# Vision tower, last block: normalization on ScalarE, small steps on GpSimd, gated rows from PSUM, mixing behind the transposes

### What does this kernel compute?

```python
def _L1_ffn_ref(x, base_w, base_b, lora_A, lora_B, router_w, router_b):
    result = jnp.einsum('bsd,od->bso', x, base_w) + base_b
    logits = jnp.einsum('bsd,ed->bse', x, router_w) + router_b
    gating = jax.nn.softmax(logits, axis=-1).astype(jnp.bfloat16)      # 8 experts
    mid = jnp.einsum('bsd,dr->bsr', x, lora_A)                         # rank 8
    lora_out = jnp.einsum('bsr,erd,bse->bsd', mid, lora_B, gating.astype(jnp.float32))
    return result + lora_out * SCALING
...
h = h + _L1_attn_ref(_layernorm(h, axis=-1), ...)
h = h + _L1_ffn_ref(_layernorm(h, axis=-1), ...)
```

### What was edited?

ScalarE forms the normalized rows as `residual * rstd + shift`, with `shift = -mean * rstd`. GpSimd adds eps, takes the root, makes `shift` in two steps, and negates the softmax's maximum. The mid rows are read from PSUM where the gated rows are made, and their scale goes into the gates. `mix` of a tile waits for the gated rows of the tile before; on TensorE it stands behind both transposes. The lists of VectorE, ScalarE and GpSimd are put in another order, with other lags.

```diff
-    c.power = sb("power_h", [P, 1])
+    c.power = sb("power_h", [P, 4])
...
-        pool.memset(c.power[:, :], -0.5)
+        for n, value in enumerate((EPS, -0.5, -1.0, -1.0 / WS)):
+            pool.memset(c.power[:, n:n + 1], value)
...
             def inverse_root(t, s):
-                pool.wait_ge(eps_added, t + 1)
+                pool.wait_ge(h_known, t + 1)
                 if later(t):
                     pool.wait_ge(x3_made, t - 1)
-                pool.tensor_tensor(rstd[:, s:s + 1], var_eps[:, s:s + 1], power[:, :], ALU.pow).then_inc(rstd_made, 1)
-
-            skewed(pool, TILES, (0, inverse_root))
+                pool.tensor_tensor(var_eps[:, s:s + 1], mean_var[:, s, 1:2], power[:, 0:1], ALU.add).then_inc(eps_added, 1)
+                pool.wait_ge(eps_added, t + 1)
+                pool.tensor_tensor(rstd[:, s:s + 1], var_eps[:, s:s + 1], power[:, 1:2], ALU.pow).then_inc(rstd_made, 1)
+                pool.wait_ge(rstd_made, t + 1)
+                pool.tensor_tensor(product[:, s:s + 1], mean_var[:, s, 0:1], rstd[:, s:s + 1], ALU.mult).then_inc(product_made, 1)
+                pool.wait_ge(product_made, t + 1)
+                pool.tensor_tensor(shift[:, s:s + 1], product[:, s:s + 1], power[:, 2:3], ALU.mult).then_inc(shift_made, 1)
+
+            def negate_top(t, s):
+                pool.wait_ge(top_found, t + 1)
+                if later(t):
+                    pool.wait_ge(exp_made, t - 1)
+                pool.tensor_tensor(neg_top[:, s:s + 1], top[:, s:s + 1], power[:, 3:4], ALU.mult).then_inc(top_negated, 1)
+
+            skewed(pool, TILES, (2, inverse_root), (5, negate_top))
...
-            skewed(act, TILES, (5, turned_hi), (0, add_bias), (6, gated_to_hi), (5, exp))
+            def norm(t, s):
+                wait_apart(act, shift_made, t + 1, passed)
+                if later(t):
+                    act.wait_ge(turned, t - 1)
+                act.activation(x3[:, s:s + 1, :], residual[:, bass.ds(t, 1), :], ACT.Identity, bias=shift[:, s:s + 1],
+                               scale=rstd[:, s:s + 1]).then_inc(x3_made, 1)
+
+            skewed(act, TILES, (3, norm), (5, turned_hi), (0, add_bias), (6, gated_to_hi), (5, exp))
...
-            def plus_eps(t, s):
...
-            def norm(t, s):
...
-            def negate_top(t, s):
...
-            def keep_mid(t, s):
...
-                dve.tensor_scalar(gates[:, s, :], exps[:, s, :], inv[:, s:s + 1], None, ALU.mult).then_inc(gates_made, 1)
+                dve.tensor_scalar(gates[:, s, :], exps[:, s, :], inv[:, s:s + 1], 1.0 / WS, ALU.mult, ALU.mult).then_inc(gates_made, 1)
...
-                dve.wait_ge(mid_made, t + 1)
...
-                                  mid[:, s, None, :].to_broadcast([P, GATED, RANK]), ALU.mult).then_inc(gated_made, 1)
+                                  ps_m[:, s, None, 0:RANK].to_broadcast([P, GATED, RANK]), ALU.mult).then_inc(gated_made, 1)
...
-            skewed(dve, TILES, (6, invert_sum), (4, norm), (6, make_gates), (2, add_x), (6, keep_mid), (5, turned_lo),
-                   (6, gate), (2, h_stats), (7, finish), (5, highest), (2, h_mean_var), (5, negate_top), (2, plus_eps),
-                   (6, gated_to_lo))
+            skewed(dve, TILES, (6, invert_sum), (2, add_x), (6, make_gates), (2, h_stats), (6, gate), (5, turned_lo), (7, finish),
+                   (2, h_mean_var), (5, highest), (6, gated_to_lo))
...
-                    pe.wait_ge(mid_made, t - 1)
+                    pe.wait_ge(gated_made, t)
...
-            skewed(pe, TILES, (7, add_lora), (6, base), (5, mix), (6, turn_gated), (0, turn_back), (4, turn))
+            skewed(pe, TILES, (7, add_lora), (6, base), (0, turn_back), (4, turn), (5, mix), (6, turn_gated))
```

More of the change, by code:

```diff
@@ L2012, in final_block @@
         rstd = sb("rstd_h", [P, 2])
+        product = sb("mean_times_rstd_h", [P, 2])
+        shift = sb("shift_h", [P, 2])
         x3 = sb("x3", [P, 2, D])
@@ L2020, in final_block @@
         gates = sb("gates", [P, 2, GATED], mybir.dt.bfloat16)
-        mid = sb("mid", [P, 2, RANK])
         gated_pair = sb("gated_pair", [P, 2, 2, P], F16)
@@ L2034, in final_block @@
         top_found, top_negated, exp_made = sem("top_found"), sem("top_negated"), sem("h_exp_made")
-        mid_made, inv_made, gates_made, gated_made = sem("mid_made"), sem("inv_made"), sem("gates_made"), sem("gated_made")
+        shift_made, product_made = sem("h_shift_made"), sem("h_product_made")
+        inv_made, gates_made, gated_made = sem("inv_made"), sem("gates_made"), sem("gated_made")
         gated_turned, gated_hi, gated_split = sem("gated_turned"), sem("gated_hi"), sem("gated_split")
```

### Where does the old version spend its time?

How to read it: one execution, slowest core, us unless ns; L and a number is a source line. 1 busy time by engine, 2 the same in 40 slices (tenths; PEclk the granted TensorE clock), 3 DMA queues, 4 the chain that set the end, 5 groups by cost and what they waited for, 6 DMA issues and landing times. The chain is left out here.

```text
span 1969.9 us, 69664 instructions
## 1 busy us (share of the span) xinstructions
PE 1764.7 (90%) x29661; PEld 1141.2 (58%) x29662; DVE 1200.9 (61%) x2455; ACT 1108.4 (56%) x2012; POOL 1034.4 (53%) x792
## 2 busy tenths in 40 slices
PE   7799967599999932999999999999999999999967
PEld 6567656487888820455555555555555555555544
DVE  6587745555555467565656656666566565665568
ACT  6576633345444323566666666666666666665444
POOL 5333345200000045677777777777777777777511
PEclk9899955699999965999999999999999999999989
DMA  5395021322222132100000000000000000000001
GB/s 177 113 403 201 2 76 70 132 91 85 85 85 86 45 105 68 36 30 3 30 3 30 3 30 6 27 29 3 30 3 30 3 30 3 30 3 3 3 20 47
DMA packets 45607, 111.09 MB, mean 56 GB/s; under 512 B 6606, under 2 KB 23892, under 8 KB 43286
## 3 DMA queue, kind: packets, MB, share of 16 engines
q1 hardware_dynamic: 40596, 94.24, 13.5%
q0 software_dynamic: 4736, 12.85, 1.9%
q10 hardware_dynamic: 4, 0.00, 0.0%
HBM read 58.37 MB, written 48.69 MB: 54 GB/s over the span
## 5 line engine op out<-in xcount | busy, mean ns | idle before, releaser
L1849 PE MATMUL ps_kv<-layer_w_pair,pair 128*128 128x512 f16 x2304 | 546.1, 380 | 0.0
L1779 DVE SCALAR_TENSOR_TENSOR kv<-ps_kv,kv_b 128x512 f32<-128x512 f32 x384 | 265.6, 692 | 380.0 <-PE ps_kv L1849 363.5
L1676 POOL TENSOR_TENSOR kv_pair<-kv,kv_pair 128x1024 f16<-128x1024 f32 x192 | 409.7, 2134 | 136.5 <-ACT kv_pair L1717 136.5
L1849 PEld LDWEIGHTS ps_kv<-layer_w_pair,pair 128*128 128x128 f16 x2304 | 209.4, 98 | 227.0 <-issue 0.6
L1717 ACT ACTIVATE kv_pair<-kv 128x1024 f16<-128x1024 f32 x192 | 200.9, 1047 | 128.7 <-DVE kv L1779 128.7
L1687 POOL TENSOR_TENSOR outer_pair<-outer,outer_pair 128x1024 f16<-128x1024 f32 x96 | 204.8, 2134 | 128.1 <-ACT outer_pair L1747 128.1
L1747 ACT ACTIVATE outer_pair<-outer 128x1024 f16<-128x1024 f32 x96 | 101.5, 1057 | 229.2 <-DVE outer L1798 229.2
L137 PE MATMUL ps_q_or_x<-pair,layer_w_pair 128*128 128x392 f16 x1152 | 213.6, 334 | 7.2 <-PEq L1374 7.2
L137 PE MATMUL ps_q_or_x<-y_pair,layer_w_pair 128*128 128x392 f16 x1152 | 208.7, 331 | 1.2 <-DVE state L1806 1.2
L1414 POOL MEMSET ident_f<- 128x128 f32 x1 | 0.2, 204 | 341.1 <-POOLq L1186 341.1
L137 PEld LDWEIGHTS ps_q_or_x<-pair,layer_w_pair 128*128 128x128 f16 x1152 | 111.1, 97 | 102.5 <-DVE layer_w_pair L1553 7.6
(11 more groups left out here) (271 smaller groups left out, 2913.1 us busy)
## 6 DMA issues: line engine op xcount, KB each, us to landing
queue<-zeros SPq DMA_DIRECT2D x53, 512.0 KB, 5.8
patches<-in_patches_dram SPq DMA_DIRECT2D x25, 384.0 KB, 3.1
layer_w_raw<-in_qkv_w_dram SPq DMA_DIRECT2D x12, 768.0 KB, 4.2
expert_w_raw<-in_in_w_dram SPq DMA_DIRECT2D x8, 1024.0 KB, 4.9
expert_w_raw<-in_out_w_dram SPq DMA_DIRECT2D x8, 1024.0 KB, 7.2
x_tile<-queue SPq DMA_DIRECT2D x28, 256.0 KB, 2.7
answers<-y_tile SPq DMA_DIRECT2D x27, 256.0 KB, 2.1
answers<-zeros SPq DMA_DIRECT2D x8, 512.0 KB, 6.2
```

Source lines behind the costliest of these rows:

```text
L1676: pool.tensor_tensor(kv_pair[:, parity, j, LO], kv[:, j], kv_pair[:, parity, j, HI], ALU.subtract).then_inc(kv_split, 1)
L1779: dve.scalar_tensor_tensor(kv[:, j, p % BATCH, :], ps_kv[:, p % 2, :], 1.0 / WS, kv_b[:, s, :], ALU.mult, ALU.add).then_inc(kv_copied, 1)
L1849: mm = pe.matmul(ps_kv[:, p % 2, :], x, w_qkv[:, b, m, D:3 * D], start=(n == 0), stop=(n == len(terms) - 1))
```

### What were the times without the change?

| | us |
|---|---|
| median of 3 runs | 1976.21 (1975.58 to 1980.29) |
| the profiled execution's own time | 1971.68 |
| its span in the profile | 1969.9 |
| VectorE busy, 1930 to 1950 | 18.11 of 20 |
| TensorE busy, 1930 to 1950 | 15.01 of 20 |
| ScalarE busy, 1930 to 1950 | 10.46 of 20 |
| GpSimd busy, 1930 to 1950 | 3.99 of 20 |

### What was expected?

A ring of waits through VectorE, GpSimd and the exponential was taken to bound the last block: 2.05 + 1.95 + 0.65 = 4.65 us, 1.6 more per tile in some 22 steps, about 35 us; forecast 2011 us, range 1995 to 2026.

### What happened to the run time?

The kernel now needs 1.4% more time.

| | before | changed |
|---|---|---|
| median of 4 runs, us | 1975.89 (1974.00 to 1980.29) | 2004.91 (2001.72 to 2008.88) |
| ratio to before, 95% interval | 1 | 1.0145 [1.0125, 1.0164] |
| profiled execution's own time, us | 1971.68 | 2003.12 |
| its span, us | 1969.9 | 2001.4 |
| mean distance from one reciprocal to the next, us | 3.08 | 4.24 |

The change makes the kernel 29 us slower. The last row is the pace of a tile in the middle of the last block: the mean of the sixth to the seventeenth of the 24 distances between the starts of the softmax's reciprocal on VectorE.

What follows compares the result with a forecast made beforehand.

Steps and rivals of the forecast that it cites:

- The ring binds, not any engine's load: Last block: a closed round of waits through GpSimd, exponential and VectorE sets the tile time, 4.65 us against VectorE's 2.4.
- The negation behind the root closes the ring: GpSimd negates the maximum only behind the root's four operations; the exponential, and through it VectorE's next step, waits for that.
- Size of the ring: Last block, one round through VectorE, GpSimd and the exponential: 4.65 us, 1.6 more per tile.
- VectorE's part: VectorE from reciprocal to the aggregation's end, without normalization, mid copy and maximum: 2.05 us, where it took 2.54.
- GpSimd's part: GpSimd's start, power, four small operations and three waits for its own results: about 1.95 us.
- The single operations: GpSimd, an operation on one column, extrapolated from 64 and 196 columns: about 0.2 us each.
- a wait for its own result: GpSimd, each operation waiting for the one before: 0.1 to 0.2 us, three such waits.
- From the negation's end to the reciprocal: Exponential on ScalarE, accumulator and the way to VectorE's reciprocal: about 0.65 us.
- How often it binds: The round of waits sets the tile time in some 22 of the 32 steps: about 35 us.
- The matmul reordering decides nothing: TensorE's new order lies inside the round of waits and does not set the time; no size given.
- By VectorE's load alone a tile would fall to about 2.4 us: Last block: with four of VectorE's fourteen operations taken away, its load alone would allow about 2.4 us, from 3.06.

### Why was the prediction right, and where its sizes were off?

The main cause of the 29 us is a ring through GpSimd. Before, GpSimd took the power alone; the change gives it four small operations per tile (eps, power, two multiplications), each waiting for the one before, and the negation of the softmax's maximum behind them in the same list. The exponential waits for the negation, VectorE's next step begins by waiting for the exponential, and that step's aggregation starts GpSimd's four operations again. The ring took 4.18 us in one tile of the trace, and the pace, the mean time from tile to tile in the middle of the block, went from 3.08 to 4.24 us.

- **The ring binds, not any engine's load: right.** The prediction set the time by the way round, not by VectorE's work. With one of GpSimd's four operations left out the pace fell from 4.24 to 3.96, all of that operation and its wait, though GpSimd was idle 2.7 us per tile. With the negation put first and the normalization one step later, all work staying where it was, the pace fell to 3.39 and the time to 1987.74 us, ratio to before 1.0064.
- **The negation behind the root closes the ring: right for the changed kernel, but half of the cause.** The prediction named one exit of GpSimd's chain, the negation. With the negation put first alone, the kernel took 2015.85 us, more than the changed one: the normalization, first in ScalarE's list, then waited 1.2 us per tile for the root's shift. With the normalization one step later alone nothing moved (pace 4.27). Only both together opened the ring.
- **Size of the ring: 4.65 forecast, 4.18 measured.** VectorE's part was forecast at 2.05 and took 2.08 (reciprocal at 1947.02 to the aggregation's end at 1949.10). GpSimd's part was forecast at 1.95 and took 1.68. The single operations were right (0.19 for 0.2), but a wait for its own result cost 0.08 and not 0.15, there are three of them, and the negation followed without any. From the negation's end to the reciprocal 0.65 was forecast and 0.42 measured: the prediction took 0.36 from the accumulator's read to the reciprocal from one tile of the kernel before, and in the changed kernel these starts lie 0.22 apart (1946.80 and 1947.02).
- **How often it binds: 22 steps forecast.** The 35 us came from 1.6 us more in 22 steps. Measured were 24.8 us more over the 24 distances between reciprocals, short at the end (the last three are 2.3 to 2.5), and 2.8 us more ahead of the first. The forecast of 2011 us was 6 us above the measured 2004.91. The ring's size alone would have put it some 10 us too high (22 steps at 1.6 in place of 1.16 us); the 2.8 us ahead of the first reciprocal, which the prediction did not count, gave part of that back, and to that extent the closeness is luck.
- **"The matmul reordering decides nothing": right for the changed kernel.** With mixing put back ahead of the transposes on TensorE the pace was 4.23. It stops being right once GpSimd's ring is cut: on top of the negation put first and the later normalization the same edit brought the pace from 3.39 to 3.12 and the time from 1987.74 to 1976.54 us.
- **"By VectorE's load alone a tile would fall to about 2.4 us": the load was right, the tile was never seen.** With the negation first, the normalization one step later and TensorE's order of before all together, VectorE was busy 15.88 of 20 us against 18.11 before, about 2.48 per tile of 3.12, and the kernel took 1976.54 us, 0.1% more than before (ratio 1.0011 [1.0001, 1.0021]). VectorE was the busiest engine of the block, but taking work from it did not pay. By that run's trace another ring holds the pace: mixing waits for VectorE's low part, the maximum for mixing, the exponential for GpSimd's negation, VectorE's next step for the exponential. No run took this ring apart. The Trainium skill (Perfetto Trace Analysis, section Identifying the Most-Contended Engine) advises to optimize the engine of highest occupancy first; for lowering that engine's load the trace of this block does not bear that out, since its busy time came down by 2.2 of 20 us and the time did not.

### What carries over to other kernels?

In a software pipeline where every engine takes its list in order, count not only each engine's work per step but every ring that leads from an operation through other engines back to the same operation one step later; its length is a floor of the step however idle its engines are. A short operation that others wait for does not belong behind a chain of dependent operations on an engine that is otherwise idle: either put it ahead or give the chain's result a step more, and look for every exit of the chain, since opening one alone only moves the wait. When an engine near the limit is to be relieved, work out the next ring first; here, with the ring through GpSimd opened and TensorE's order put back, the next one stood at 3.12 us, where the kernel before had 3.08.

### What did the runs show of the hardware?

TensorE's granted clock went with the pace. Between 1930 and 1950 it was 1.00 in the kernels with a pace of 3.08 to 3.39 us, 0.91 with one of GpSimd's operations left out (3.96), 0.83, 0.74 and 0.67 in the three kernels at 4.23 to 4.27 (0.74 is the changed one), and 0.51 with the negation put first alone (4.91). In the changed kernel it changed from tile to tile: 0.50 from 1933 to 1941, 1.00 from 1946 to 1954. Six matmuls of the base product took 1.49 us in the first stretch (1939.17) and 0.82 in the second (1946.63). The Trainium skill (TensorE: Matmul & The Clock Gate, section What's actually happening) gives the clock two levels, 1.2 and 2.4 GHz; the 0.50 and the 1.00 of these stretches agree, and 0.74 is a mean over both.

What TensorE did more of in the changed kernel was wait: 0.7 to 0.8 us per tile ahead of the low-rank product (in the kernel before 0.36, and 0.4 ahead of mixing), and in some tiles another 0.5 to 1.6 ahead of the transposes. It waited 1.00 ahead of the transposes at 1931.50, just before the clock fell; but it waited 1.01 at 1948.46 and 1.55 at 1952.94 too, and there the clock stayed full. What decides it these rows do not show. At the slow clock one round of TensorE, from low-rank product to low-rank product, took 4.35 us (1921.37 to 1925.72) and up to 4.79 (1933.56 to 1938.35), more than the ring's 4.18 to 4.27; but after two or three such rounds the clock was full again, and the distances between reciprocals in these stretches stayed between 4.20 and 4.41.

What the slow clock cost depended on the ring. Where TensorE was a link of it (negation put first alone) tiles took 4.9 to 5.1 us at a clock of 0.51 and 4.50 to 4.72 at 0.87. Where it was not (the changed kernel with TensorE's order of before, clock 0.83) they kept to 4.20 and 4.25.

An addition or a multiplication on a single column took 0.19 us on GpSimd, a power 0.55, and the next one that needed the result started 0.08 after its end. The normalization of 128x256 took 0.59 us on ScalarE against 0.41 on VectorE.
